# Attention scores from 32-channel row tiles in a wavelet and spectral kernel on eight cores

**Trace summary.** The page is one execution under the profiler, slowest core; times in us unless marked ns, Lnnn a source line. Parts: engine busy times, 40 slices in busy tenths (PEclk is TensorE's granted clock), DMA queues, the critical chain, the costliest instruction groups (busy, mean ns, idle before and its releaser), DMA issues. The chain is left out here.

```text
span 323.9 us, 8775 instructions; the slowest of 8 cores (321.9 to 323.9 us)
## 1 busy us (share of the span) xinstructions
PE 299.2 (92%) x3144; PEld 249.7 (77%) x3144; DVE 253.4 (78%) x530; ACT 233.6 (72%) x563; POOL 158.7 (49%) x243
## 2 busy tenths in 40 slices
PE   1888899999997999999999999999999999999772
PEld 1787687877866887878888888888888888788672
DVE  5899988899999677777856556778575988987883
ACT  3857786877765686877876767799888899886121
POOL 6454545563543442444355445665666755544400
PEclk9999999999999899999999999999999999999999
DMA  7950005100000000000011111221222222112105
GB/s 157 225 58 4 0 2 127 25 16 17 12 8 18 0 18 16 5 16 17 15 23 32 29 24 34 37 47 27 37 54 49 34 60 42 20 32 49 36 24 132
DMA packets 38182, 12.77 MB, mean 39 GB/s; under 512 B 32283, under 2 KB 35867, under 8 KB 38140
## 3 DMA queue, kind: packets, MB, share of 16 engines
q1 hardware_dynamic: 38140, 12.22, 18.7%
HBM read 6.71 MB, written 4.19 MB: 34 GB/s over the span
## 5 line engine op out<-in xcount | busy, mean ns | idle before, releaser
L1207 PE MATMUL ps_score<-z_keys,q_t 128*128 128x256 f32 (+1 forms) x352 | 84.1, 365 | 1.3 <-issue 0.9
L734 DVE TENSOR_REDUCE row_max<-ps_score 128x8 f32<-128x512 f32 (+2 forms) x88 | 58.3, 662 | 27.4 <-PE ps_score L1207 22.5
L1207 PEld LDWEIGHTS ps_score<-z_keys,q_t 128*128 128x128 f32 x352 | 57.4, 192 | 6.4 <-issue 1.2
L739 DVE TENSOR_TENSOR prob<-ps_score,row_max 128x512 f32<-128x512 f32 (+1 forms) x88 | 58.7, 667 | 3.0
L1227 PE MATMUL ps_u<-prob_t,values 64*32 64x256 f32 (+3 forms) x1280 | 54.8, 295 | 0.8 <-issue 0.5
L997 ACT ACTIVATE prob<-prob 128x512 f32<-128x512 f32 (+1 forms) x88 | 53.3, 606 | 2.9 <-DVE prob L739 2.9
L935 ACT ACTIVATE u_t<-ps_u 128x512 f32<-128x512 f32 (+1 forms) x64 | 31.4, 491 | 32.0 <-PE ps_u L1227 31.7
L1183 PE MATMUL ps_q<-z_t,w_score 128*128 128x128 f32 x384 | 53.7, 284 | 0.0
L1183 PEld LDWEIGHTS ps_q<-z_t,w_score 128*128 128x128 f32 x384 | 48.6, 195 | 6.3 <-issue 5.3
L935 ACT ACTIVATE prob_t<-ps_prob_t 128x512 f32<-128x512 f32 (+1 forms) x88 | 48.0, 574 | 4.7 <-PE ps_prob_t L1258 4.3
L620 POOL TENSOR_TENSOR head_pairs<-by_head 128x256 f32<-128x256 f32 x47 | 39.9, 849 | 20.6 <-DVE by_head L766 20.4
(11 more groups left out here) (126 smaller groups left out, 360.3 us busy)
## 6 DMA issues: line engine op xcount, KB each, us to landing
x_rows<-in_x SPq DMA_DIRECT2D x8, 256.0 KB, 5.8
fine<-out_ring SPq DMA_DIRECT2D x24, 64.0 KB
x_in<-fine SPq DMA_DIRECT2D x24, 64.0 KB, 2.8
out<-row_diffs SPq DMA_DIRECT2D x4, 256.0 KB, 3.4
fine_out<-out_ring SPq DMA_DIRECT2D x12, 64.0 KB
x_rows<-fine_out SPq DMA_DIRECT2D x24, 32.0 KB
coarse_rows<-low SPq DMA_DIRECT2D x4, 128.0 KB, 3.0
x_rows<-high SPq DMA_DIRECT2D x2, 256.0 KB, 4.2
```

What stands on the lines that cost most here:

```text
L734: nc.vector.tensor_reduce(row_max[:, bank, 0:groups], src, AX.X, ALU.max).then_inc(s_max, 1)
L739: nc.vector.tensor_tensor(dst, src, row_max[:, bank, 0:groups].unsqueeze(2).to_broadcast([PART, groups, seg.length]), ALU.subtract).then_i ...
L1207: last = mm(out[:, part], asking[:, first:first + PART], z_keys[:, n % 4, :, keys], start=True, stop=True)
```

**Old kernel.**

| what | before |
|---|---|
| time, median of 3 (lowest to highest) | 325.27 us (324.39 to 326.3) |
| the profiled execution's own time, and its span | 325.81 us, 323.9 us |
| PE busy | 299.2 us (92%) |
| PE weight loads busy | 249.7 us (77%) |
| VectorE (DVE) busy | 253.4 us (78%) |
| ScalarE (ACT) busy | 233.6 us (72%) |
| GpSimd (POOL) busy | 158.7 us (49%) |
| row maximum over 128x512 scores (DVE L734) | 686 ns each, x72 |
| subtraction, 128x512 (DVE L739) | 692 ns each, x80 |
| copy of transposed probabilities (ACT L935) | 574 ns each, x88 |
| keys copied into `z_keys`, 32x256 (ACT L1009) | 25.3 us in all, 372 ns each |

**Task.**

```python
def _axial_mhsa(x, p):                      # g, b, wq, bq, wk, bk, wv, bv, wp, bp
    for axis in (1, 2):                     # along columns, then along rows
        X = _layernorm(x, g, b)
        Q, K, V = (X @ w + bias, in 4 heads of 32, for each of the three)
        A = softmax(einsum(Q, K over 32) * 32 ** -0.5)   # over the tokens of one line
        x = (A V, heads joined) @ wp + bp
    return x

cur = x                                     # (4, 128, 128, 32)
for _ in range(2):                          # 2 levels of Haar wavelets
    w = _dwt2(cur); hps.append(w[..., 32:]); cur = w[..., :32]
cur = cur + 0.25 * _axial_mhsa(cur, lp_p)   # 32 x 32
for l in reversed(range(2)):                # 32 x 32, then 64 x 64
    mixed = the 3 high bands mixed by a 3 x 3 matrix
    hp_out = hp + gain * _axial_mhsa(mixed, hp_p)
    cur = _idwt2(concatenate([cur, hp_out]))
# then along the first axis: moving average of 25, plus the filtered first 64
# Fourier modes of the rest, with a complex 64 x 64 matrix per channel
return trend + filt
```

**Patch.** Scores no longer use `z_keys`, which goes away with its four copies per pair and its clearing at the start. Each slot's product now contracts only its own 32 partitions (a row tile) of the transposed tokens `z_t` and the queries `q_t`, with 64 (coarse: 32) moving columns, and each slot writes a PSUM bank of its own. All four banks belong to one unit's scores; the transposed probabilities of the unit before are written into the first one or two of them, once the subtraction has read these. So scores and transposes share four banks, where each had a pair. On the column side a unit is a chunk; on the row side it is a pair of chunks, so that there are 48 units. A fine unit has one row maximum over 128x1024 and two subtractions of 128x512, and one exponential of 128x1024. The order of the segments, the distances in steps (statistics, loads, stores) and the steps of the work in between are set anew; the eight fine column chunks of the last band now come after the coarse columns, and all 24 fine row chunks at the end.

```diff
-        self.folded = self.asked < PART
-        self.blocks = 1 if self.folded else self.asked // PART
-        self.columns = BLOCK // 2 if self.folded else BLOCK
-        self.width = self.parts * queries
-        self.split = self.width < PART
-        self.first, self.end = first, first + chunks
+        self.chunks = 2 if rows else 1
+        self.groups = self.parts * self.chunks
+        self.fine = length == HALF
+        self.columns = 2 * BLOCK if self.fine else BLOCK
+        self.slot = self.columns // CHUNK
+        self.first, self.end = first, first + chunks // self.chunks
+        self.first_pair, self.end_pair = first_pair, first_pair + chunks // 2
...
-        (HALF, HALF, HIGH, 24, False, 0),
+        (HALF, HALF, HIGH, 16, False, 0),
         (QUARTER, QUARTER, LOW, 2, False, 0), (QUARTER, QUARTER, HIGH, 6, False, 1),
-        (HALF, HALF // 2, HIGH, 8, True, 0),
+        (HALF, HALF, HIGH, 8, False, 2),
         (QUARTER, QUARTER // 2, LOW, 2, True, 0), (QUARTER, QUARTER // 2, HIGH, 6, True, 1),
-        (HALF, HALF // 2, HIGH, 16, True, 1)):
...
+        (HALF, HALF // 2, HIGH, 24, True, 0)):
...
+STATS, SCALE, TOKENS, LOAD, STORE = 4, 3, 2, 5, 4
+VALUES = 4
...
-        z_keys = sb("z_keys", [PART, 4, CHUNK, PART])
...
-        ps_score = pb("ps_score", [PART, 2, 512])
-        ps_prob_t = pb("ps_prob_t", [PART, 2, 512])
+        ps_score = pb("ps_score", [PART, CHUNK, 512])
...
-            nc.vector.memset(z_keys[:, :, :, :], 0.0).then_inc(s_cleared, 1)
+            nc.vector.memset(ln_matrix[CH:CH + 1, :, :], 1.0 / CH).then_inc(s_cleared, 1)
...
-            def scores_less_max(n, blk, seg):
-                nth = blocks_before(n) + blk
-                bank, size, groups = nth % 2, seg.columns, seg.columns // seg.length
-                dve.wait_ge(s_score, nth + 1)
-                src = ps_score[:, bank, 0:size].rearrange("p (g k) -> p g k", k=seg.length)
-                nc.vector.tensor_reduce(row_max[:, bank, 0:groups], src, AX.X, ALU.max).then_inc(s_max, 1)
-                dve.wait_ge(s_max, nth + 1)
-                if blk == 0 and n >= 2:
-                    dve.wait_ge(s_pt, blocks_before(n - 1))
-                dst = prob[:, n % 2, size * blk:size * (blk + 1)].rearrange("p (g k) -> p g k", k=seg.length)
-                nc.vector.tensor_tensor(dst, src, row_max[:, bank, 0:groups].unsqueeze(2).to_broadcast([PART, groups, seg.length]),
-                                        ALU.subtract).then_inc(s_sub, 1)
...
+            def scores_less_max(u):
+                seg = segment_of(u)
+                dve.wait_ge(s_score, u + 1)
+                src = ps_score[:, :, 0:seg.slot].rearrange("p s (g k) -> p s g k", k=seg.length)
+                most = row_max[:, u % 2].rearrange("p (s g) -> p s g", s=CHUNK)
+                nc.vector.tensor_reduce(most, src, AX.X, ALU.max).then_inc(s_max, 1)
+                dve.wait_ge(s_max, u + 1)
+                if u >= 2:
+                    dve.wait_ge(s_pt, 2 * (u - 1))
+                dst = prob[:, u % 2, 0:seg.columns].rearrange("p (s g k) -> p s g k", s=CHUNK, k=seg.length)
+                wide = most.unsqueeze(3).to_broadcast([PART, CHUNK, 4, seg.length])
+                if seg.fine:
+                    for half in range(2):
+                        slots = slice(2 * half, 2 * half + 2)
+                        nc.vector.tensor_tensor(dst[:, slots], src[:, slots], wide[:, slots], ALU.subtract).then_inc(s_sub, 1)
                 else:
...
+                    nc.vector.tensor_tensor(dst, src, wide, ALU.subtract).then_inc(s_sub, 2)
...
+            def unit_step(n):
+                if segment_of(n):
+                    scores_less_max(n)
+                if segment_of(n - 3):
+                    scale_heads(n - 3)
+                if pair_at(n, SCALE) is not None:
+                    variances(pair_at(n, SCALE))
+                if pair_at(n, STATS) is not None:
+                    start_norm(pair_at(n, STATS))
...
-                def copy_tokens():
-                    act.wait_ge(s_zt, n + 4)
-                    if n >= 2:
-                        act.wait_ge(s_q, n)
-                        act.wait_ge(s_score, blocks_before(n))
-                    src = ps_q[:, 0:2 * PART] if tokens_in_queries(n) else ps_out[:, 1, 0:2 * PART]
-                    nc.scalar.activation(z_t[:, (n // 2 + 1) % 2], src, ACT.Identity, bias=1.0).then_inc(s_tokens, 2)
-                    for slot in range(CHUNK):
-                        rows = slice(CH * slot, CH * (slot + 1))
-                        done = nc.scalar.activation(z_keys[rows, (n + 2) % 4:(n + 2) % 4 + 2, slot], src[rows].rearrange("p (cp k) -> p cp k", cp=2),
-                                                    ACT.Identity, bias=1.0)
-                    done.then_inc(s_ztc, 2)
...
+            def copy_tokens(p):
+                act.wait_ge(s_zt, p + 1)
+                if p >= 2:
+                    act.wait_ge(s_score, last_unit(p - 2) + 1)
+                nc.scalar.activation(z_t[:, p % 2], ps_q[:, 0:2 * PART], ACT.Identity, bias=1.0).then_inc(s_ztc, 1)
+            def copy_queries(u):
+                seg = segment_of(u)
+                act.wait_ge(s_q, u + 1)
+                if u >= 2:
+                    act.wait_ge(s_score, u - 1)
+                copy(q_t[:, u % 2].rearrange("p (w h q) -> p h w q", h=HEADS, q=seg.queries),
+                     ps_q.rearrange("p (h w q) -> p h w q", h=HEADS, q=seg.queries)).then_inc(s_qc, 1)
+            def exponentials(u):
+                part = prob[:, u % 2, 0:segment_of(u).columns]
+                act.wait_ge(s_sub, 2 * u + 2)
+                nc.scalar.activation(part, part, ACT.Exp).then_inc(s_exp, 1)
+            def copy_transposed(u):
+                if u >= 2:
+                    act.wait_ge(s_u, u - 1)
+                banks = 2 if segment_of(u).fine else 1
+                for bank in range(banks):
+                    act.wait_ge(s_pt, 2 * u + bank + 3 - banks)
+                    copy(prob_t[:, u % 2, BLOCK * bank:BLOCK * (bank + 1)], ps_score[:, bank]).then_inc(s_ptc, 3 - banks)
...
+            def unit_step(n):
+                if segment_of(n + 1):
+                    copy_queries(n + 1)
+                if pair_at(n, TOKENS) is not None:
+                    copy_tokens(pair_at(n, TOKENS))
+                if segment_of(n - 1):
+                    copy_transposed(n - 1)
+                if segment_of(n):
+                    exponentials(n)
+                if segment_of(n - 2):
+                    copy_attended(n - 2)
+                if pair_at(n, SCALE) is not None:
+                    deviations(pair_at(n, SCALE))
...
-                def scores(blk):
-                    g = seg[0]
-                    nth = blocks_before(n) + blk
-                    asking = q_t[:, n // 2 % 2, 2 * PART * (n % 2):] if g.split else q_t[:, n % 2]
-                    if blk == 0:
-                        pe.wait_ge(s_qc, n + 1)
-                        pe.wait_ge(s_ztc, n + 1)
-                    if nth >= 2:
-                        pe.wait_ge(s_sub, nth - 1)
-                    for part in range(g.parts):
-                        keys = slice(g.length * part, g.length * (part + 1))
-                        if g.folded:
-                            for s in range(2):
-                                out = half_rows(ps_score, s)[:, nth % 2, 0:g.columns].rearrange("p (s par k) -> p par s k", s=2, k=g.length)
-                                slots = z_keys[:, n % 4].rearrange("p (s two) k -> p two s k", two=2)
-                                last = mm(out[:, part], asking[:, g.asked * part:g.asked * (part + 1)], slots[:, s, :, keys],
-                                          start=True, stop=True)
-                        else:
-                            out = ps_score[:, nth % 2].rearrange("p (s par k) -> p par s k", s=CHUNK, k=g.length)
-                            first = g.asked * part + PART * blk
-                            last = mm(out[:, part], asking[:, first:first + PART], z_keys[:, n % 4, :, keys], start=True, stop=True)
-                    last.then_inc(s_score, 1)
...
+            def scores(u):
+                g, p = segment_of(u), pair_with(u)
+                pe.wait_ge(s_qc, u + 1)
+                if u == 0:
+                    pe.wait_ge(s_wcopy, 1)
+                    pe.wait_ge(s_mdftc, HEAD_GROUPS)
+                else:
+                    pe.wait_ge(s_sub, 2 * u)
+                if u >= 2:
+                    pe.wait_ge(s_ptc, 2 * (u - 1))
+                for group in range(g.groups):
+                    cp, part = divmod(group, g.parts)
+                    if not g.rows:
+                        cp = u - first_unit(p)
+                    keys = slice(PART * cp + g.length * part, PART * cp + g.length * (part + 1))
+                    for blk in range(max(g.asked // PART, 1)):
+                        first = g.asked * group + PART * blk
```

(150 more changed lines are left out.)

317 lines of the change are left out of this document (93 added, 224 removed).

**Predicted.** TensorE was taken to bound the kernel from about 100 us, VectorE being about as full before. Savings of 11 us (12 row pairs, 10 late chunks), 3 (early chunks) and 1 (start), less 1 (tail), gave 311 us, range 298 to 330.

**Effect.** Change in run time: -5.7%.

The changed kernel took 307.83 us (median of 4 runs, 304.93 to 310.07) against 325.6 us before: ratio 0.9428, 95% interval 0.934 to 0.9517. The ratios here are of undisturbed runs alone, so one can differ a little from the quotient of two medians. The profiled execution took 309.12 us; its slowest core, core 3, has a span of 306.9 us.

A forecast was written before the change was run, and what follows sets the result against it.

The forecast's parts named there:

- Main cause: Scores of a fine unit on TensorE: four row tiles side by side cut 2.1 us to 1.2, 0.9 us less.
- The ring of shared banks: Fine unit: scores 1.2, maximum 1.2, half a subtraction 0.7, transposes 1.2, last copy 0.6, handovers 0.3; 5.2 us.
- handovers: Fine unit, where scores and transposes share banks: 0.3 us estimated on top of the stages, within 5.2 us.
- what the rows had to give: Fine row pairs, about 5.7 us each before: 0.5 us less for each of 12.
- what held the early chunks: First 14 fine column chunks: held by VectorE, gaining about 0.2 us each from one maximum instead of two, 3 us.
- The other ten column chunks: Late fine column chunks: 0.5 us less each; together with 12 fine row pairs 11 us.
- the size of the score stage: Fine unit on TensorE: before 8 matmuls of 261 ns, 2.1 us; after 8 levels at 146 ns, 1.2 us.
- the start, the end: Kernel's start and tail: 1 us saved at the start, 1 us given back by a tail of larger units.
- The way to the other side: Row tiles' weight loads or products not overlapping: 36 fine units 0.9 us longer each, 350 us, half 335; slower 0.17.
- The key copies: ScalarE's key copies, dropped by the change: off the path except at the start, where 1 us is allowed.

**Why the prediction was right, and which of its steps missed.**

The forecast was 311 us, 14 less than before; measured were 307.8, 17.8 less. The mechanism was forecast rightly; that the number came so close is partly luck, as two misses cancelled: the fine rows gave more than forecast, and the clock took most of that back.

**Main cause, as forecast.** A fine unit is a column chunk or a pair of row chunks with lines of 64 tokens; there are 36 of them. Its score stage on TensorE became shorter, from about 1.8 us (8 matmuls of 256 columns over all 128 rows, three quarters of whose products were with zeros) to 1.05 us (32 matmuls of 64 columns on 32 rows each, the four slots, which are the 128-token tiles of a chunk, at once). In the traces the old matmuls start 216 ns apart and the new ones in groups of four 112 ns apart, the same distance as full-array matmuls of 128 columns. With 24 of the new matmuls issued again, so that the stage was 1.72 us long and nothing else changed, the kernel took 332.2 us, 24.4 more than the changed kernel's 307.8 and above the 326.3 of the kernel before. That the four row tiles work side by side is shown by the order of issue: with the same matmuls issued slot by slot, the stage took 2.54 us and the kernel 391.07 us.

**The ring of shared banks, as forecast in length.** Scores and transposed probabilities share four PSUM banks, so the scores, row maximum, first subtraction and transposes of a unit follow each other before the next scores can start. The forecast was 5.2 us for this ring, and a fine unit takes 5.23. With half of the output products left out (0.5 us less of TensorE's work a unit) the units stayed at 5.23 and the time at 307.43 us: TensorE waited instead. One link was misnamed. The forecast closed the ring with the copy of the transposed probabilities, 0.6 us, and 0.3 of handovers; in the trace that copy ends 0.2 us before the next scores start, and what fills the time from the transposes to the scores is the attention product, 1.0 us, which TensorE does in between. The transposes were forecast at 1.2 us and took 0.99, the first subtraction at 0.7 and took 0.80. The length is right because these misses are small and of opposite sign.

**Missed: what the rows had to give.** The forecast took 5.7 us for a pair of fine row chunks before the change, so 0.5 us for each of 12 pairs, 6 us. Most chunks took 3.04 us, a pair 6.1, and the first eight 3.26 each; all 24 went from 74.7 to 62.8 us, 11.9 less. The count of row maxima in a 20 us window was too coarse a measure. The coarse rows, forecast unchanged, gave 2.9 us.

**Missed: what held the early chunks.** The forecast said that VectorE holds the first 14 fine column chunks, and allowed them 0.2 us each for one maximum in place of two, 3 us. They gave 3.6, but not in that way. From 45 to 76 us of the kernel before (core 4) TensorE was busy for 31.00 of 31 us and VectorE for 27.04, and the chunks took 5.6 to 5.8 us like the later ones. After the change most take 5.23, a gain of about 0.45 each. Single long units took part of it back, above all one of 7.12 us in which TensorE waits 2.02 us, as VectorE mixes coarse bands for 2.19 us ahead of the row maximum; before the change the like wait, 1.83 us, fell just behind the first 14. That the sum of 3 came near is luck. The other ten column chunks gave 6.5 us against 5 forecast.

**Missed: the size of the score stage.** The forecast took busy time over count for the old stage, 261 ns for each of 8 matmuls, or 2.1 us; from start to start it was 1.8 us. The new stage was forecast at 1.2 us and took 1.05. The saving on TensorE is about 0.75 us and not 0.9; since the ring limited what comes through, this did no harm.

**Missed: the start, the end and the clock.** Clearing the keys' buffer was to save 1 us at the start, and larger units to cost 1 us at the end. The first scores came 2.1 us later instead, at 23.7 us; on core 5, 1.15 us of TensorE's wait there is for ScalarE to copy a spectral product out of the third or fourth bank, which the scores now use too. The end took 1.5 us more. And the clock was not in the forecast at all. A core that kept 2.4 GHz gained 22.1 us (321.9 to 299.8); the slowest gained 17.0 (323.9 to 306.9). So a core at full clock gained 8 us more than the 14 forecast, and the 7 us between it and the slowest core, whose clock fell, hide most of that.

**The way to the other side.** The forecast priced row tiles that do not overlap at 0.9 us for each of 36 units, and came to 350 us, or 335 for half of it. 36 times 0.9 is 32 us, which on 325 gives 358, and 341 for half. Issued slot by slot, the stage took 2.54 us, below the 3 of that case, yet the kernel took 391.07: each fine unit grew by 1.45 us, since the whole stage stands in the ring, the coarse units, left out of that price, grew too, and the clock was lower (0.920 to 0.946 on average).

**The key copies.** The forecast called them off the path. For the kernel before this was not tested by itself, but its trace agrees where it was looked at: TensorE never paused from 45 to 76 us while the copies ran. For the changed kernel it depends on their place: in one piece between the transposes and the copy of the probabilities they took it to 343.1 us, in pairs where ScalarE idles to 311.17. So their 47.6 us of ScalarE time are not what the gain consists of, but dropping them is what lets scores and transposes share banks cheaply in this order of work. The Trainium skill ("TensorEngine Tiling (Array Packing)", Gotcha 1: PSUM Pressure) says that row tiles write to different banks; the traces show what that arrangement costs here, a ring as long as TensorE's own work, and no run tried row tiles in one bank. The new order of segments and the pairs as units were not undone alone either. Together with the shared banks they leave the kernel no faster than before once the score time is put back, 332.2 us against 326.3; how much each costs or saves is open.

**What to carry to other kernels.**

When products of small depth are kept apart by zeros, give each its own rows of the array and issue them in turn, row tile after row tile: here a level of four came every 112 ns, where single matmuls on the same rows also came every 112 ns. Before buffers are shared to pay for it, write down the ring that they close, with all that an in-order engine does inside it. Once the ring is as long as the busiest engine's work, further cuts outside it give nothing (0.5 us a unit, no gain), and what is set inside it costs nearly in full (key copies of 1.5 us lengthened a unit by 1.26). Take stage lengths from start to start of the same instruction, not from busy time over count.

**What the runs showed of the hardware that was not expected.**

- A single wait of TensorE can be followed by the lower clock. On core 3 of the changed kernel TensorE waited 2.02 us and was busy for 2.99 of the 5 us from 85 to 90 us; from 90 to 95 us the granted clock was 0.59, that is, mostly 1.2 GHz. The score stage and the queries behind it then took 1.91 and 1.87 us instead of 1.05 and 1.0. On core 5 a wait of the same length was followed by 1.00, so the wait alone does not decide. With the waits near 88 and 270 us filled with spare transposes, none of the eight cores fell there, where two and three had; this is one execution of each kernel.
- Matmuls of 64 columns with 128 columns of weights on the same 32 rows start 112 ns apart, as far apart as full-array matmuls of 128 columns (the queries) in the same trace. Four on different rows start within 20 ns of each other, and the next four 112 ns later. Neighbouring slots overlap even when issued one slot after the other: the next began 0.50 us into the 0.9 us of the one before.
- 47.5 us of instructions on an engine that was otherwise busy for 59% of the span cost 35 us in one place of its order; in another, 52.5 us of them cost 4 to 5 us on a core that kept its clock.
